# Reordering ScalarE's work in each slot, and moving the softmax denominators to earlier slots, in a fused attention and mixture-of-experts kernel

### Which function is being tuned?

```python
def attention(x, Wqkv, bqkv, Wo, bo):
    kqv = (x @ Wqkv + bqkv).reshape(b, s, 3, 16, 32)
    q, k, v = kqv[:, :, 0], kqv[:, :, 1], kqv[:, :, 2]
    scores = einsum('bsnh,btnh->bnst', k, q) / sqrt(32)
    scores = triu(scores) + -10000.0 * tril(ones, k=-1)
    attn = softmax(scores, axis=2)
    out = einsum('bnkq,bknh->bqnh', attn, v).reshape(b, s, 512)
    return out @ Wo + bo

x = x + attention(layernorm(x), Wqkv, bqkv, Wo, bo)
h = layernorm(x)
# router: sigmoid, the best 3 of 8 groups, the best 4 experts, capacity 1.25
# routed = scatter of w * (silu(h @ W_gate) * (h @ W_up)) @ W_down
# shared = (silu(h @ sg.T) * (h @ su.T)) @ sd.T
x = x + routed + shared
```

### Which lines change?

In ScalarE's program the sums of exponentials and the exponential of the shift go behind the slot's copies, normalisations and high parts, where they were ahead of them. In a quarter of a turn the inverse denominators are spread in slot 17 (was 22), turned in slot 21 (was 25, behind the value product of slot 24), copied in slot 22 (was 26) and multiplied in slot 27 (was 28). The amount of work is the same.

```diff
 PV_SLOT = {base + 24: q for q, base in enumerate(QUARTER)}
-DEN_SLOT = {base + 25: q for q, base in enumerate(QUARTER)}
-SPREAD_SLOT = {base + 22: q for q, base in enumerate(QUARTER)}
-READ_SLOT = {base + 26: q for q, base in enumerate(QUARTER)}
-ATT_SLOT = {base + 28: q for q, base in enumerate(QUARTER)}
+DEN_SLOT = {base + 21: q for q, base in enumerate(QUARTER)}
+SPREAD_SLOT = {base + 17: q for q, base in enumerate(QUARTER)}
+READ_SLOT = {base + 22: q for q, base in enumerate(QUARTER)}
+ATT_SLOT = {base + 27: q for q, base in enumerate(QUARTER)}
...
                         exp(i - 1, *EXP_SLOT[slot])
                     if attn and slot in READ_SLOT:
                         den_copy(i - 1, READ_SLOT[slot])
-                    if slot in SUM_SLOT:
-                        q, f = SUM_SLOT[slot]
-                        of = score_group(i, q, proj, attn)
-                        if of:
-                            sums(*of, f)
-                    if slot in SHIFT_SLOT:
-                        of = score_group(i, SHIFT_SLOT[slot], proj, attn)
-                        if of:
-                            shift_exps(*of)
                     if in_first(i) and slot in SPLIT_SLOT:
                         weights_hi(SPLIT_SLOT[slot])
                     copies(par, slot, groups)
...
                     if attn and slot in AHI_SLOT:
                         att_hi(i - 1, AHI_SLOT[slot])
+                    if slot in SUM_SLOT:
+                        q, f = SUM_SLOT[slot]
+                        of = score_group(i, q, proj, attn)
+                        if of:
+                            sums(*of, f)
+                    if slot in SHIFT_SLOT:
+                        of = score_group(i, SHIFT_SLOT[slot], proj, attn)
+                        if of:
+                            shift_exps(*of)
```

### What does the profiler show before the change?

How to read it: one execution, slowest core, us unless ns; L and a number is a source line. 1 busy time by engine, 2 the same in 40 slices (tenths; PEclk the granted TensorE clock), 3 DMA queues, 4 the chain that set the end, 5 groups by cost and what they waited for, 6 DMA issues and landing times. The chain is left out here.

```text
span 2418.6 us, 48656 instructions
## 1 busy us (share of the span) xinstructions
PE 2187.7 (90%) x13868; PEld 1141.6 (47%) x13868; DVE 1534.6 (63%) x5008; ACT 1645.0 (68%) x4025; POOL 1122.6 (46%) x1558
## 2 busy tenths in 40 slices
PE   7678999999999999989999998999898885999997
PEld 3234444444444444444444444444444343666664
DVE  4545666666666666666666766576656654677774
ACT  5687676867686868676868776777676623666664
POOL 3134143444444444444444444444442535778885
PEclk9789999999999999999999999999999897999999
DMA  6012122222222222222222222222212015999996
GB/s 228 15 51 63 55 74 55 75 63 63 61 68 66 63 68 72 60 67 59 66 63 63 62 63 63 62 62 63 62 45 80 6 50 181 248 253 244 248 245 127
DMA packets 158382, 222.55 MB, mean 92 GB/s; under 512 B 37824, under 2 KB 91168, under 8 KB 158144
## 3 DMA queue, kind: packets, MB, share of 16 engines
q1 hardware_dynamic: 129472, 177.58, 24.5%
q0 software_dynamic: 28672, 42.12, 8.7%
HBM read 112.65 MB, written 56.46 MB: 70 GB/s over the span
## 5 line engine op out<-in xcount | busy, mean ns | idle before, releaser
L741 ACT ACTIVATE junk<-junk,nmax 128x512 f32<-128x512 f32 (+3 forms) x1024 | 572.0, 567 | 144.1 <-DVE nmax L1044 140.7
L1044 DVE CUSTOM_DVE_ANT_0 junk<-scores,maskrow 128x512 f32<-128x512 f32 (+3 forms) x1024 | 467.5, 487 | 200.6 <-PE scores L587 160.5
L731 ACT ACTIVATE probs<-scores_T 128x512 f32<-128x512 f32 x640 | 379.6, 600 | 99.4 <-PE scores_T L604 99.3
L1207 POOL TENSOR_SCALAR_AFFINE_SELECT probs<-probs 128x256 f32<-128x256 f32 x512 | 194.8, 416 | 354.1 <-ACT probs L731 353.7
L587 PE MATMUL scores<-stack_k,stack_q 96*128 96x512 f16 (+3 forms) x1024 | 250.2, 306 | 79.0 <-DVE nmax L1044 77.0
L1216 POOL DMA_INDIRECT slots_dram<-rec,idx x256 | 263.1, 1028 | 118.3 <-issue 105.4
L604 PE MATMUL scores_T<-stack_q,stack_k 97*128 97x512 f16 (+3 forms) x1024 | 251.3, 307 | 41.0 <-ACT probs L731 26.9
L1193 POOL TENSOR_TENSOR xres<-xres,bo 128x512 f32<-128x512 f32 x64 | 81.3, 1273 | 274.1 <-DMA xres<-in_x 274.1
L741 ACT ACTIVATION_READ_ACCUMULATOR junk<-junk,nmax 128x1 f32 x1024 | 208.4, 204 | 0.0
L1341 POOL DMA_INDIRECT out<-ex_y,ex_sidx x96 | 182.8, 1904 | 44.8 <-issue 28.3
L211 PE MATMUL dense<-xT_hi,wqkv_hi 128*128 128x512 f16 x512 | 197.1, 385 | 1.5 <-DVE xT_lo L1014 1.5
(11 more groups left out here) (250 smaller groups left out, 5527.2 us busy)
## 6 DMA issues: line engine op xcount, KB each, us to landing
stack_q<-split_q SPq DMA_DIRECT2D x384, 64.0 KB, 2.0
stack_k<-split_k SPq DMA_DIRECT2D x384, 64.0 KB, 2.5
out<-xres SPq DMA_DIRECT2D x67, 256.0 KB, 3.0
x2n<-in_x SPq DMA_DIRECT2D x64, 256.0 KB, 3.6
xres<-in_x SPq DMA_DIRECT2D x64, 256.0 KB, 2.9
x2n_dram<-x2n SPq DMA_DIRECT2D x16, 1024.0 KB, 4.4
ex_raw_wg<-in_W_gate SPq DMA_DIRECT2D x32, 512.0 KB, 4.9
ex_raw_wu<-in_W_up SPq DMA_DIRECT2D x32, 512.0 KB, 6.7
```

The source lines that it names most:

```text
L731: act.activation(to, at, ACT.Exp, scale=SCALE / (QS * QS)).then_inc(exp_done, 1)
L741: last = act.activation(x, x, ACT.Exp, scale=-1.0, bias=c["nmax"][:, hg % 2, m:m + 1], accum_out=c["sums"][:, hg % 2, m:m + 1])
L1044: last = dve.tensor_tensor_reduce(out=c["junk"][:, JUNK_AT[f], at:at + cols], in0=ps["scores"][f % 2][:, at:at + cols], in1=c["maskrow"][: ...
L1207: last = pool.affine_select(out=blk, in_=blk, compare_op=ALU.is_ge, fill=0.0, base=0, pattern=[[0, 2], [1, P]], channel_multiplier=-1)
```

### What were the times without the change?

| what | value |
|---|---|
| time, median of 3 runs | 2413.99 us (2407.67 to 2415.81) |
| profiled execution, its own time | 2420.31 us |
| span of the profiled execution | 2418.6 us |
| PE (TensorE matmul) busy | 2187.7 us, 90% of the span |
| ACT (ScalarE) busy | 1645.0 us, 68% |
| DVE (VectorE) busy | 1534.6 us, 63% |
| POOL (GpSimd) busy | 1122.6 us, 46% |
| PE busy from 1000 to 1400 us | 375.25 of 400 us, granted clock 0.99 |
| ACT busy from 1000 to 1400 us | 291.29 of 400 us |
| DVE busy from 1000 to 1400 us | 263.88 of 400 us |

### Did it help?

Run time stayed within half a per cent, up by 0.49%.

The changed kernel takes 2424.61 us (median of 25 runs, 2417.57 to 2434.02), beside 2414.37 us for the kernel before (also the median of 25 runs). The ratio is 1.0049, with a 95% interval of 1.0037 to 1.0062: slower by half a per cent.

A forecast was written before the change was run, and what follows sets the result against it. The prediction took TensorE as the limit in the turns, busy 375 of 400 us. Its terms, -12 - 12 - 2 + 10 + 4 = -12 us, led from 2414 to 2402 us, with a range of 2380 to 2422 us.

The forecast's parts named there:

- TensorE is the limit, only its idle time can change: In the turns, TensorE is busy 375 of 400 us; no engine loses work, so only TensorE's idle time can shrink.
- The sums put back let the maxima come sooner: TensorE's waits for VectorE's maxima, 48.9 us from 300 to 1800 us: a quarter comes back, 12 us.
- The same order takes about 12 of 16.3 us off the wait for the low part of the hidden values: Shared expert's down product: with the 0.71 us sum behind the high part, about 12 of TensorE's 16.3 us go.
- The earlier denominators free ScalarE of 24.7 us of waits for the transposes: Denominators turned ahead of the value product free ScalarE of 24.7 us of waits, counted as 2 us on TensorE.
- 10 us for exponentials that start later: Sums queue behind copies waiting for TensorE; its 9.8 us of waits for ScalarE's exponentials double, a loss of 10 us.
- 4 us for late `junk` buffers: Late junk buffers hold up VectorE's maxima, a loss of 4 us more.
- The transposes of slot 21, three slots behind the last bank of transposed scores: Slot 21's transposes come only three slots behind that bank; named as a cost, sized only for the slower case.
- the strongest way to slower: Sums behind blocked copies: 20 us at exponentials, 13 us at slot 21's transposes, gains halved (-13 us), 2434 us; slower overall 0.17.

### Why was the prediction wrong?

The main cause: TensorE turns the inverse denominators in slot 21 of each quarter, and there waits for all ten exponentials of the group; in the first quarter of each turn these are late, because ScalarE stands up to 5.6 us in the second layer norm's normalisation, waiting for GpSimd. This wait of TensorE was 0 before and 36.3 us between 300 and 1800 us after; in exchange 13.5 us of waits for GpSimd's masks at the value product went away. With the four denominator slots of the first quarter alone put back it fell to 1.9 us and the time from 2424.6 to 2413.0 us (ratio to before 1.0000); with ScalarE's normalisation six slots later instead it also fell to 1.9 us and the time to 2394.9 us. A smaller part lies elsewhere: put on the new order alone (2404.8 us), the new slots cost 20 us, 12 of them in the first quarter and 8 in the other three, where the exponentials are hardly late. The clock isn't behind the loss: in 13 turns TensorE spent 44.4 us at its lower clock level before and 17.1 us after, and its idle time grew by 15.4 us.

The forecast was 2402 us, 0.5% faster; it became 2424.6 us, 0.5% slower. Step by step:

- *TensorE is the limit, only its idle time can change.* The limit is right; that only idle time can change is not. With the new order alone the same matmuls of 13 turns took 1430.8 instead of 1440.0 us of busy time, as TensorE spent 20.5 instead of 44.4 us at the lower clock (1.2 GHz). The forecast had no term for this. And busy time says little about small stalls. In the profile a 512-column matmul has 0.38 us while the next one starts 0.22 us after it, so that a stall under 0.16 us shows as busy. The distances between value products show the loss that the sums of waits show only roughly. The Trainium skill ("Perfetto Trace Analysis", Identifying the Most-Contended Engine) calls matmul busy share a poor measure of how close a kernel is to roofline, because pipelined matmuls look smaller in the trace. That it is a poor measure agrees with this trace, where busy time of TensorE fell from 2187.7 to 2182.7 us while the span grew by 6.9 us. The reason differs: here the records, 0.38 us, are longer than the 0.22 us between starts.
- *The sums put back let the maxima come sooner, worth 12 us of TensorE's 48.9 us of waits for them.* For this wait the mechanism and the size were right: with the new order alone it fell to 37.8 us, and the kernel took 2404.8 us, ratio 0.9957 (0.9936 to 0.9978). That the time fell by nearly the forecast 12 us is partly luck. The value product's wait for masks rose by 13.2 us at the same time, so that idle time didn't fall; what fell is busy time, because TensorE's stand of 1.8 us for the maxima, between the value products of the second and the third quarter, behind which the clock often dropped, became 0.8 us. Of the 1.77 us a turn won between these two, 0.97 us are waiting and 0.8 us faster matmuls.
- *The same order takes about 12 of 16.3 us off the wait for the low part of the hidden values.* Wrong: 16.3 us and 24 times in every kernel of the new order. The 0.71 us sum that stood ahead of the high part was a sum of the slot before, not of the same slot, and reordering inside a slot doesn't move it. After, the timeline shows the same pair again:

```profile
999.42 0.71 ACT L741 ACTIVATE junk<-junk,nmax 128x512 f32<-128x512 f32 x1
...
1000.13 0.62 ACT L715 ACTIVATE hT_hi<-glu 128x512 f16<-128x512 f32 x1
...
1001.53 0.39 PE L211 MATMUL dense<-sdT_hi,hT_hi 128*128 128x512 f16 x1 [0.69 <-DVE hT_lo L1035]
```

- *The earlier denominators free ScalarE of 24.7 us of waits for the transposes, 2 us on TensorE.* ScalarE's wait fell only to 16.3 us, and no gain on TensorE shows: the change was slower than its new order alone, and with the normalisation moved the two are alike (0.9928 and 0.9910).
- *Against it, 10 us for exponentials that start later, at the transposed scores.* It didn't come: 9.8 us before, 9.9 us after. Nor did the 4 us for late `junk` buffers: VectorE waited 10.2 us for them before and 10.7 us after.
- *The transposes of slot 21, three slots behind the last bank of transposed scores.* This is the step that failed. The sum had nothing for it; only the strongest way to slower had it, with 0.2 us at each of 64 transposes, 13 us. The distance in slots was taken for a distance in time, and spread evenly over all quarters. It is 1.4 to 4.7 us in the first quarter of 13 turns between 300 and 1800 us, 0.2 to 0.4 us in some second quarters, and nothing in the others. The profile before had what was needed: ScalarE waited 42.9 us for GpSimd in 24 normalisations, up to 5.3 us at a time, and the value product of the same quarter already stood up to 3.7 us for masks that follow the last exponential.

The two parts should have been judged apart. The order alone gains 0.43%, the slots alone lose 1.06% (2440.8 us), and together they lose 0.49%.

The part of this that went unforeseen on the side of the order is that sums behind a stalled normalisation push the ninth and tenth exponentials back by about 1 us more. With the normalisation moved, the new order is worth 1.0% (2389.7 against 2414.6 us) instead of 0.43%.

The smaller part of the loss is 0.5 to 0.7 us a turn, ahead of the value products of the second and fourth quarters. It can be read from the traces in the main, though nothing was run to test it. The change also moved the spreading of the inverses on VectorE from slot 22 to 17 of a quarter. In the second quarter it now stands ahead of a bank's maxima, and TensorE waits longer for them. After:

```profile
830.35 0.43 DVE L1071 COPY att<-rden 128x512 f32<-128x512 f32 x1
...
832.20 0.39 PE L587 MATMUL scores<-stack_k,stack_q 96*128 96x512 f16 x1 [0.52 <-DVE nmax L1044]
```

and with the new order alone:

```profile
824.25 0.39 PE L587 MATMUL scores<-stack_k,stack_q 96*128 96x512 f16 x1 [0.21 <-DVE nmax L1044]
...
824.80 0.42 DVE L1071 COPY att<-rden 128x512 f32<-128x512 f32 x1
```

In the mean this wait is 0.67 us after and under 0.3 us with the new order alone. The waits of 0.25 us at the second quarter's transposes come on top.

What stays open: 0.2 us a turn ahead of the fourth quarter's value product. And why the stall differs from turn to turn (1.4 to 4.7 us at the transposes). It follows the residual's load into SBUF through GpSimd in the turn that was read; loading earlier wasn't tried.

### What carries over to other kernels?

When work moves to an earlier place in an in-order program, look at when its inputs are really ready in the worst repetition, and not at how many slots lie between; one stall of another engine can use up the whole distance. A stall that costs nothing is a margin in use: moving the normalisation left the kernel before as it was (ratio 1.0018, 0.9997 to 1.0039), and took 1.2% from the changed kernel. Sums of waits are not the whole time either: compare TensorE's busy time for the same matmuls and its granted clock too, since a long stand can be followed by slower matmuls. And a reordering inside a slot moves only what stands in the same slot: check in the program, not only in the timeline, that the instruction ahead belongs to it.

### What did the runs show of the hardware?

The granted clock rounds to 0.99 from 300 to 1800 us before and after, and still differs where it counts: in 13 turns TensorE was at the lower level (1.2 GHz) for 44.4 us before, 17.1 us after, and 0 us in the changed kernel with its normalisation later. In the eight kernels here, every such stretch between 300 and 1800 us lasted 3.4 or 6.8 us and began within a stand of TensorE of 1.8 us or more, or up to 1.7 us behind its end; not every such stand was followed by one (9 of the 13 of 1.8 us before). Single executions of the kernel before show the same: 2399.46 us at a mean granted clock of 0.972, and 2423.59 us at 0.964. No run changed the clock by itself, so that its share of each gain is read, not tested.

ScalarE keeps strictly to its program's order: the ninth exponential, with its scores ready, stood behind a normalisation that waited 5.27 us. The Trainium skill states this too ("TensorE: Matmul & The Clock Gate", Architectural detail: the array is 16× 32×32, not 1× 128×128): ScalarE's queue is strict first-in, first-out. The trace agrees.
